# Three score banks, single maxima, a diagonal image for the maximum rows and shorter value groups in a gated cross-attention and expert kernel

### What is the reference?

```python
x = x + tanh(g_xattn) * attention(layernorm(x), ctx, ctx)   # x (32, 56, 128), ctx (32, 1500, 96), 16 heads of 8
x = x + tanh(g_ffn) * experts(layernorm(x))                 # 8 experts, 128 -> 512 -> 128, exact gelu, top 2 gates
# attention: softmax((q @ Wq + bq) (ctx @ Wk + bk)^T / sqrt(8)) (ctx @ Wv + bv) @ Wo + bo
```

### What does the change do?

The eight PSUM banks are dealt anew: three for score units and three for single maximum tiles instead of two and two pairs. A score unit waits for the exponential of unit u - 3; a maximum job is one tile of 128 by 500, and waits for the reduction of the third before it. The negated maxima are multiplied on VectorE into a diagonal image of 128 columns for each tile, and one matmul with a stationary operand of ones gives the row. The front and the table of steps are new: 15 single maxima come before the loop. Values are weighted for six units at a time. SyncE copies the first keys in two parts rather than three and issues the expert weights behind all keys. Seven instead of five expert groups of the first tokens lie in the loop; the second tokens' groups use the three score banks. Some small tiles share the memory of others that are no longer in use.

```diff
...
-    GROUP = 12
+    GROUP = 6
...
-    PAIRS_OF_MAX = [(m, m + 2, g, g + 1) for g in range(NG) for m in range(0, MH, 2)]
-    FIRST_PAIRS = len(PAIRS_OF_MAX)
-    PAIRS_OF_MAX += [(MH, MH + 2, g, g + 1) for g in range(NG)] + [(MT - 1, MT, 0, 2), (MT - 1, MT, 2, NG)]
-    NP = len(PAIRS_OF_MAX)
...
-    FRONT = [("key", 0, 2), ("max", 0, 0), ("select",), ("max", 0, 1), ("value", 0, 0), ("max", 0, 2),
-             ("value", 0, 1), ("max", 0, 3), ("value", 0, 2), ("key", 1, 0), ("max", 0, 4),
-             ("key", 1, 1), ("max", 0, 5), ("key", 1, 2), ("row", 0, 0)]
...
-    OWN_STEPS = (0, 1, 3, 4, 5)
-    NEXT_STEPS = (9, 11, 13, 15, 17, 19, 21, 23)
-    LATE_STEPS = (1, 3, 5)
-    ROW_STEPS = (22, 8)
-    KEY_STEPS = (10, 14, 16)
-    VALUE_STEPS = {0: (2, 4, 7), 1: (2, 4, 20), 2: (10, 16, 20)}
-    ACC_STEP, HEADS_STEP, PROJECT_STEP, TOKENS_STEP = 3, 6, 8, 14
+    MAXES = [(m, g) for g in range(NG) for m in range(MH)]
+    FIRST_MAXES = len(MAXES)
+    MAXES += [(m, g) for g in range(NG) for m in range(MH, MT)]
+    NM = len(MAXES)
+    BANKS = 3
...
+    FRONT = [("key", 0, 2), ("max", 0, 0), ("select",), ("max", 0, 1), ("max", 0, 2), ("value", 0, 0),
+             ("max", 0, 3), ("max", 0, 4), ("value", 0, 1), ("max", 0, 5), ("max", 0, 6), ("value", 0, 2),
+             ("max", 0, 7), ("max", 0, 8), ("key", 1, 0), ("max", 0, 9), ("max", 0, 10), ("key", 1, 1),
+             ("max", 0, 11), ("key", 1, 2), ("max", 0, 12), ("max", 0, 13), ("row", 0, 0), ("value", 1, 0),
+             ("max", 0, 14)]
...
+    FRONT_MAXES = 15
+
+    SPREAD = (5, 6, 7, 8, 10, 11, 12, 13, 15, 16, 17, 18, 19, 21, 22, 23)
+    MAX_STEPS = {0: (0, 1, 2, 3, 4, 5, 6, 7, 8, 10, 11, 12, 13, 15, 16, 17, 18, 19, 21, 22, 23),
+                 1: (0, 1, 2, 3, 4) + SPREAD, 2: (0, 1, 2, 3, 4) + SPREAD, 3: (0, 1, 2, 3, 4, 5, 6)}
+    ROW_LAG = 2
+    KEY_STEPS = (9, 14, 20)
+    VALUE_STEPS = {0: (None, 2, 6), 1: (2, 5, 11), 2: (9, 14, 20)}
+    ACC_STEP, HEADS_STEP, PROJECT_STEP, TOKENS_STEP = 3, 5, 7, 13
     LOGITS_STEP, GATES_STEP, BIAS_STEP = 3, 18, 20
-    HIDDEN_STEPS = (7, 10, 13, 16, 21)
+    HIDDEN_STEPS = (7, 9, 11, 14, 17, 20, 23)
...
-        scores_ps = psum("scores_ps", [P, 2, 512])
-        prep_ps = psum("prep_ps", [P, 4, 512])
+        scores_ps = psum("scores_ps", [P, BANKS, 512])
+        prep_ps = psum("prep_ps", [P, BANKS, 512])
...
-        neg_max = sb("neg_max", [P, MT, P - SR], F32R)
-        ident_r = sb("ident_r", [P, P], F32R)
+        neg_max = sb("neg_max", [P, MT])
+        max_diag = sb("max_diag", [P, MH, P], F32R)
+        ones_r = sb("ones_r", [P, P], F32R)
...
-            for g in range(NG):
+            for g, tiles in ((0, slice(0, GT)), (NG - 1, slice(GT, KT))):
                 sp.wait_ge(k_l_ready, g + 1)
                 for quad in range(QUADS // 2):
-                    copy_key_rows(0, quad, slice(GT * g, GT * g + GT), k_part_copied[g])
+                    copy_key_rows(0, quad, tiles, k_part_copied[g > 0])
             load_ctx(2)
             for quad in range(QUADS // 2, QUADS):
                 copy_key_rows(0, quad, slice(0, KT), k_copied[0][1])
 
             copy_keys(1)
             load_ctx(3)
+            copy_keys(2)
+            copy_keys(3)
             for n in range(4):
                 load_weights(W1, w1, n, w1_loaded)
-            copy_keys(2)
...
             def max_job(b, i):
-                m0, m1, g0, g1 = PAIRS_OF_MAX[i]
-                if b >= 1 and i in (0, FIRST_PAIRS):
-
-                    dve.wait_ge(neg_max_ready, 2 * b - (i == 0))
-                dve.wait_ge(max_scored, NP * b + i + 1)
-                part = part_max[:, m0:m1, g0] if m1 - m0 == 2 else part_max[:, m0, g0:g1]
-                nc.vector.reduce_max(part, max_banks(b, i)[:, :, 0:CK], AX_X).then_inc(max_reduced, 1)
-                if i in (FIRST_PAIRS - 1, NP - 1):
-                    negate_max(b, i == NP - 1)
-
-            def negate_max(b, n):
+                m, g = MAXES[i]
+                dve.wait_ge(max_scored, NM * b + i + 1)
+                nc.vector.reduce_max(part_max[:, m, g:g + 1], max_bank(b, i)[:, 0:CK], AX_X).then_inc(max_reduced, 1)
+                if i in (FIRST_MAXES - 1, NM - 1):
+                    spread_maxima(b, int(i == NM - 1))
+
+            def spread_maxima(b, n):
 
                 first, end = ((0, MH), (MH, MT))[n]
-                dve.wait_ge(max_reduced, NP * b + (FIRST_PAIRS, NP)[n])
-                if b >= 1:
-
-                    dve.wait_ge(max_transposed, 2 * b + n - 1)
-                else:
-                    dve.wait_ge(neg_zeros_ready, 1)
-                nc.vector.tensor_reduce(neg_max[:, first:end, 0], part_max[:, first:end], AX_X, ALU.max, negate=True
+                dve.wait_ge(max_reduced, NM * b + (FIRST_MAXES, NM)[n])
+                nc.vector.tensor_reduce(neg_max[:, first:end], part_max[:, first:end], AX_X, ALU.max, negate=True
                                         ).then_inc(neg_max_ready, 1)
+                dve.wait_ge(neg_max_ready, 2 * b + n + 1)
+                if b or n:
+                    dve.wait_ge(max_transposed, 2 * b + n)
+                nc.vector.tensor_tensor(
+                    max_diag[:, 0:end - first],
+                    neg_max[:, first:end].rearrange("p (m a) -> p m a", a=1).to_broadcast([P, end - first, P]),
+                    ident.rearrange("p (a r) -> p a r", a=1).to_broadcast([P, end - first, P]),
+                    ALU.mult).then_inc(diag_ready, 1)
...
-                if NP * b + i >= 2:
-                    pe.wait_ge(max_reduced, NP * b + i - 1)
-                banks = max_banks(b, i)
-                for k, (m, g) in enumerate((m, g) for m in range(m0, m1) for g in range(g0, g1)):
-                    last = mm(banks[:, k, 0:CK], q_h[b % 2][:].rearrange("p h q -> p (h q)")[:, m * P:(m + 1) * P],
-                              key_h[b % 2][:, GT * g:GT * g + GT], start=True, stop=True)
-                last.then_inc(max_scored, 1)
+                        pe.wait_ge(k_h_ready, NG * (b - 1) + g + 1)
+                if NM * b + i >= BANKS:
+                    pe.wait_ge(max_reduced, NM * b + i - BANKS + 1)
+                mm(max_bank(b, i)[:, 0:CK], q_h[b % 2][:].rearrange("p h q -> p (h q)")[:, m * P:(m + 1) * P],
+                   key_h[b % 2][:, GT * g:GT * g + GT], start=True, stop=True).then_inc(max_scored, 1)
 
             def row_job(b, n):
                 bank = claim(("row", b, n))
-                pe.wait_ge(neg_max_ready, 2 * b + n + 1)
+                pe.wait_ge(diag_ready, 2 * b + n + 1)
                 if b == n == 0:
-                    pe.wait_ge(ident_ready, 1)
-                first, end = ((0, MH), (MH, MT))[n]
-                for m in range(first, end):
-                    last = mm(bank[0:P - SR, (m - first) * P:(m - first + 1) * P], neg_max[:, m], ident_r[:],
-                              start=True, stop=True)
-                last.then_inc(max_transposed, 1)
+                    pe.wait_ge(ones_r_ready, 1)
+                width = (MH, MT - MH)[n] * P
+                mm(bank[:, 0:width], ones_r[:], max_diag[:].rearrange("p m r -> p (m r)")[:, 0:width],
+                   start=True, stop=True).then_inc(max_transposed, 1)
...
-                if b == 0 and n == 0 and t % GT == 0:
-                    pe.wait_ge(k_part_copied[t // GT], 16 * 3 * QUADS // 2)
+                if b == 0 and n == 0 and t in (0, GT):
+                    pe.wait_ge(k_part_copied[t > 0], 16 * 3 * QUADS // 2)
...
-                if u >= 2:
-                    pe.wait_ge(exp_done, u - 1)
+                if u < BANKS:
+                    pe.wait_ge(*front_banks_read[u])
+                else:
+                    pe.wait_ge(exp_done, u - BANKS + 1)
                 for g in (2 * n, 2 * n + 1):
-                    last = mm(scores_ps[0:KP, u % 2, (g % 2) * QN:(g % 2 + 1) * QN], keys[0:KS, b % 2, g, t],
+                    last = mm(scores_ps[0:KP, u % BANKS, (g % 2) * QN:(g % 2 + 1) * QN], keys[0:KS, b % 2, g, t],
                               q_quad[b % 2][0:KS, g], start=True, stop=True)
...
-                    if e < 4:
-                        pe.wait_ge(max_reduced, NP * B)
+                    if e < BANKS:
+                        pe.wait_ge(max_reduced, NM * B)
                     else:
-                        pe.wait_ge(hidden_kept, e - 3)
+                        pe.wait_ge(hidden_kept, e - BANKS + 1)
                 else:
-                    if e >= 4 and e % 2:
-                        pe.wait_ge(hidden_kept, NE + (e - 4) // 2 + 1)
-                    elif e >= 4:
-                        pe.wait_ge(gelu_done, NE // 2 + e - 3)
-                    elif e >= 2:
-                        pe.wait_ge(summed, e + 1)
+                    if e >= BANKS and (e - BANKS) % 2:
+                        pe.wait_ge(hidden_kept, NE + (e - BANKS) // 2 + 1)
+                    elif e >= BANKS:
+                        pe.wait_ge(gelu_done, NE // 2 + e - BANKS + 1)
...
```

(104 more changed lines are left out.)

24 lines of the change are left out of this document (8 added, 16 removed).

### What did one profiled run look like?

One profiled execution on the slowest core, in us unless ns is written; L12 is line 12 of the kernel. 1 busy time (PEld: TensorE's weight loads), 2 busy tenths in 40 slices (PEclk: granted clock), 3 DMA queues, 4 the chain that ended last, 5 costly groups with the idle time before them and its releaser, 6 DMA issues.

```text
span 147.4 us, 3745 instructions; the slowest of 8 cores (142.5 to 147.4 us)
## 1 busy us (share of the span) xinstructions
PE 132.2 (90%) x1498; PEld 110.4 (75%) x1498; DVE 81.5 (55%) x150; ACT 84.8 (58%) x172; POOL 55.6 (38%) x74
## 2 busy tenths in 40 slices
PE   6989959876998989999997999998989999999990
PEld 3338729855876976879775978786877999999990
DVE  5627777752279273377474667636722355675430
ACT  3186437793288489588476557755737862247200
POOL 4239899497379504969900200004000002400000
PEclk9999999996899999999999999999999999999999
DMA  4864448999999999991989000000000000000000
GB/s 104 213 183 96 104 103 188 202 241 241 237 237 306 269 219 239 230 371 69 211 204 204 21 4 2 0 4 0 0 4 0 4 0 0 4 0 16 0 0 22
DMA packets 5632, 16.77 MB, mean 114 GB/s; under 512 B 1327, under 2 KB 2956, under 8 KB 5614
## 3 DMA queue, kind: packets, MB, share of 16 engines
q1 hardware_dynamic: 5326, 16.25, 45.2%
q10 hardware_dynamic: 288, 0.27, 0.6%
HBM read 7.15 MB, written 0.11 MB: 49 GB/s over the span
## 4 chain that ended last, share of the span: by engine, by line
PE 63%; SPq 10%; ACT 6%; DVE 6%; DMA 6%; issue 5%; POOL 1%; ACTq 0%; POOLq 0%
PE pv_ps L1111 14%; PE scores_ps L1098 11%; PE prep_ps L1199 10%; SPq L418 9%; PE prep_ps L1183 7%; DMA keys<-key_h 6%; PE prep_ps L1041 5%; DVE part_max L756 5%; ACT prob_all L701 4%; PE misc_ps L1063 4%; PE misc_ps L1206 3%; PE scores_ps L1183 2%; ACT q_quad L637 1%; PE pv_ps L1012 1%; PE misc_ps L1018 1%
## 5 line engine op out<-in xcount | busy, mean ns | idle before, releaser
L756 DVE TENSOR_REDUCE part_max<-prep_ps 128x2 f32<-128x1000 f32 (+1 forms) x44 | 50.1, 1151 | 31.2 <-PE prep_ps L1041 30.6
L701 ACT ACTIVATE prob_all<-scores_ps 125x448 f32<-125x448 f32 x96 | 49.3, 546 | 21.9 <-PE scores_ps L1098 18.9
L1098 PE MATMUL scores_ps<-q_quad,keys 97*125 97x224 f32 x192 | 40.2, 297 | 6.3 <-ACT prob_all L701 3.1
L1098 PEld LDWEIGHTS scores_ps<-q_quad,keys 97*125 97x125 f32 x192 | 30.4, 187 | 16.6 <-ACT prob_all L701 6.1
L1041 PE MATMUL prep_ps<-key_h,q_h 128*128 128x500 f32 x84 | 27.7, 407 | 0.4 <-DVE q_h L921 0.4
L1111 PE MATMUL pv_ps<-prob_all,val_gelu 125*17 125x112 f32 x768 | 21.5, 271 | 0.0
L1111 PEld LDWEIGHTS pv_ps<-prob_all,val_gelu 125*17 125x17 f32 x768 | 19.2, 102 | 1.3 <-issue 0.2
L537 POOL TENSOR_TENSOR key_l<-key_full,key_h 128x500 fp32r<-128x500 f32 x12 | 15.0, 1254 | 3.3 <-ACT key_full L629 2.6
L1041 PEld LDWEIGHTS prep_ps<-key_h,q_h 128*128 128x128 f32 x84 | 13.0, 191 | 2.1 <-DVE q_h L921 1.2
L1183 PE MATMUL prep_ps<-x2T,w 128*128 128x112 f32 x96 | 12.7, 276 | 0.5 <-DVE part_max L756 0.5
L474 POOL TENSOR_TENSOR var_eps<-mean_var,ln_eps_c 112x1 f32<-112x1 f32 (+1 forms) x3 | 0.6, 191 | 31.7 <-DVE mean_var L742 31.7
(11 more groups left out here) (121 smaller groups left out, 145.8 us busy)
## 6 DMA issues: line engine op xcount, KB each, us to landing
keys<-key_h SPq DMA_DIRECT2D x28, 187.5 KB, 6.3
w<-W_dram SPq DMA_DIRECT2D x8, 512.0 KB, 8.9
keys<-key_l SPq DMA_DIRECT2D x14, 187.5 KB, 6.1
ctx_gelu<-ctxT_dram SPq DMA_DIRECT2D x3, 562.5 KB, 8.1
keys<-key_h SPq DMA_DIRECT2D x12, 62.5 KB, 2.0
ctx_gelu<-ctxT_dram SPq DMA_DIRECT2D x3, 187.5 KB, 4.3
keys<-key_l SPq DMA_DIRECT2D x6, 62.5 KB, 2.0
later<-later_dram SPq DMA_DIRECT2D x1, 249.0 KB, 5.9
```

The source lines that it names most:

```text
L701: nc.scalar.activation(prob_of(u), scores_ps[0:KP, u % 2, 0:HALF], ACT.Exp, scale=SCALE).then_inc(exp_done, 1)
L756: nc.vector.reduce_max(part, max_banks(b, i)[:, :, 0:CK], AX_X).then_inc(max_reduced, 1)
L1098: last = mm(scores_ps[0:KP, u % 2, (g % 2) * QN:(g % 2 + 1) * QN], keys[0:KS, b % 2, g, t], q_quad[b % 2][0:KS, g], start=True, stop=True)
```

### How long did it take before?

| | before |
|---|---|
| time, median of 3 runs | 149.82 us (149.14 to 150.83) |
| profiled execution: span of its slowest core, first to last instruction | 147.4 us (cores 142.5 to 147.4) |
| busy in that span | TensorE 132.2, its weight loads 110.4, ScalarE 84.8, VectorE 81.5, GpSimd 55.6 us |
| chain that ended last, by engine | TensorE 63%, SyncE's queue 10%, ScalarE 6%, VectorE 6%, DMA 6%, issue 5% |
| score units, line 1098 | 40.2 us busy in 192 matmuls |
| first-pass maxima on VectorE, line 756 | 50.1 us busy in 44 reductions |
| exponentials on ScalarE, line 701 | 49.3 us busy in 96 |
| granted TensorE clock, by core | 0.965 to 1.000 of full speed |

### What happened to the run time?

Change in run time: -4.1%.

The changed kernel takes 142.62 us (median of 4 runs, 142.4 to 144.2) where the kernel before takes 149.48 us beside it (148.94 to 150.83). The ratio is 0.9592 with a 95% interval of 0.9541 to 0.9642, so it is faster by about 4%. Some executions of a kernel come out slower, with a lower granted clock on several cores: ratios here compare the faster executions alone, while times are medians of all. The profiled execution took 142.4 us and its slowest core's span is 140.2 us, against 147.4 us before.

What follows compares the result with a forecast made beforehand. TensorE was taken to bound the kernel from the first score unit to the last value group. Terms: 149.8 + 1 (front) - 2.5 (waits) - 1.2 (row) - 1 (clock) = 146.1; predicted 146.2 us, between 142.8 and 150.0.

Steps and rivals of the forecast that it cites:

- The waits of the loop: TensorE idles 4.6 us in three loop stretches; a third score bank and shorter value groups take away about half, 2.5 us.
- The sign of the row: Row of maxima as one matmul instead of three or four: saves about 0.15 us eight times, 1.2 us.
- The cost of the front: Before the loop, more VectorE work starts the first score unit about 2 us later; half comes back, cost about 1 us.
- The clock: Idle at 34 us, then a slow value group while the clock row fell to 0.6; less dip gains about 1 us.
- VectorE's images: Eight diagonal images at about 0.6 us each, another 5 us of VectorE work; in the loop it fits into idle time.
- its single maxima: 84 single maxima on VectorE, 672 ns each against 1199 for a pair: some 6 us more, fitting into the loop's idle time.
- The strongest way to the other side: Front's longer VectorE chain and singles TensorE awaits each step cost 2 us more than they give: 152 us; slower 0.14.
- The tail: The kernel's end: only moves two hidden groups into the loop, so it gains nothing.

### Why was the prediction right in its direction, and what it had wrong?

The forecast was 146.2 us (142.8 to 150.0; its terms add up to 146.1), 3.6 us less than the 149.8 of before, most of it by TensorE's waits in the loop. Measured side by side it was 142.62 against 149.48 us; the ratio of 0.9592 on 149.8 is 143.7 us, a gain of 6.1 us and 1.7 times the one forecast. The main cause is one that was named: with a third score bank TensorE no longer waits for ScalarE ahead of a score unit; 3.1 us of its score matmuls' idle time ended with an exponential before, none after. With score units waiting two exponentials deep again and all else as changed, the kernel took 149.98 us, and cores at full clock 6.5 us more. The value groups of half the length are needed too, but in the changed kernel not for that wait: with groups of twelve it took 149.1 us, though the score units' share of TensorE stayed at 21.9 us; what grew were the gaps ahead of the rows of maxima, from 4.3 to 8.4 us, and the number of cores that fell to half clock. With both undone it took 156.73 us.

- **The waits of the loop were mis-sized, and by the wrong measure.** The forecast took TensorE's idle time in three stretches, 4.6 us, and about half of it, 2.5 us, as the gain of the third bank and the shorter groups. Idle time is 4.4 us in the same stretches of the changed kernel. What fell is the time that score units take on TensorE, gaps and busy time together: from 33.9 to 22.1 us on a core at full clock. Idle time misses a part of it, since a matmul that begins behind a gap counts as busy for longer: such score matmuls added 0.36 us each, those close behind another about 0.11. Undoing the third bank's slack brought the score units back to 29.3 us and cost 6.5 us on such a core (140.0 against 146.5 us); groups of six alone, put into the kernel before, brought them from 33.9 to 31.2 us.
- **The sign of the row was wrong.** One matmul instead of four was to save 1.2 us. It takes 0.47 us against 0.40, and TensorE waits for the diagonal image on VectorE ahead of it: the gaps before the eight rows grew from 1.4 to 4.3 us. With the row made as before and all else as changed, the kernel took 139.76 us, 2.9 us less. The forecast counted the images as VectorE's work that fits into its idle time; the work fits, but it stands between the last maximum and the row.
- **The cost of the front was about right, as far as the traces show.** It was put at 1 us, with the first score unit 2 us later. The first exponential begins at 23.9 us against 21.9 on core 6, and 1.5 us later in the mean of the eight cores; the thirteenth, the first that needs the key copies of the second half of the heads, begins at 34.4 against 32.6 us, with six units' values more done by then. As forecast, the wait for those copies, 1 to 2 us on four of eight cores, is gone. The new order of transfers isn't needed for most of that: with the old order one core of eight waited, for 0.3 us, and the time was 143.64 us. No run put the front back alone.
- **The clock was mis-sized.** 1 us was set down for one dip to half clock behind the wait for keys. In the kernel before, the slowest core lies 3 to 4 us above the cores with full clock (146.0 and 147.0 against 142.8 and 143.2 us, medians); in the changed kernel 0.45 us (140.45 against 140.0). So about half of the gain on the slowest core is that it is no longer slower than the others. In every trace of these kernels a stretch at half clock ahead of the last output follows a gap in TensorE's work: before, behind the front's two gaps (0.70 and 0.87 us) on two cores, behind the wait for keys on one, behind a gap of 0.94 us at 77 us on three. But other cores of the same executions had the same gaps and kept the full clock, so what decides it on a core stays open, and so does which part of the change keeps the clock up. With groups of twelve in the changed kernel, the gaps ahead of the rows reached 2.2 us, 76 of 88 cores ran stretches at half clock, and the time was 6.5 us longer, of which 1.5 us shows on full-clock cores. The granted clock there goes from 1.00 to 0.50, its lower level of 1.2 GHz. The Trainium skill's page "TensorE: Matmul & The Clock Gate" (section "HAM oscillation — how this bites in real kernels") describes a loop whose waits between bursts of matmuls bring TensorE to its lower clock each time. The traces agree in that half clock came behind gaps; they differ in that gaps of about 1 to 2 us, shorter than the waits of that loop, were followed by it, and not on every core.
- **VectorE's images were sized well, its single maxima too dear.** The eight images took 5.4 us, where 5 were forecast. The singles were to cost 6 us more than the pairs; at 673 ns each they are as long as forecast, but where one follows another closely they overlap: five in a row take 3.02 us, about 0.6 each, half of a pair's 1199 ns. So VectorE was busy with maxima for 52.7 us against 50.1, 2.6 us more, and in all for 90.5 against 81.5. Apart from each other two singles take 1346 ns, 147 ns more than a pair. The Trainium skill's page "VectorE: DVE Perf Modes" (section "The TRN2 errata — SBUF-src ops pay a fixed extra latency per instruction") lists 120 fixed cycles at 0.96 GHz for a VectorE operation from PSUM to SBUF, beside a part that grows with its size: by that an estimate of 125 ns an instruction. The 147 ns here are near it.
- **The strongest way to the other side didn't come, but the costs were large.** Singles and the longer front were to cost 2 us more than they give. On a core at full clock rows, maxima and the rest took 9.6 us more of TensorE's time (3.7, 2.4 and 3.5), against 11.7 us that the score units gave back. With groups of six alone put into the kernel before, such cores are at 140.75 us: all the rest of the change gains 0.75 us there, and with the row made as before it gains 3.4 us (137.3 us).
- **The tail was rightly put at nothing.** From the last value group to the end core 6 took 27.6 us before and 27.5 us after.

How much of the costs belongs to single maxima and how much to the new table of steps wasn't tried apart, nor a third score bank in the kernel before, where pairs of maxima fill the banks.

### What carries over to other kernels?

Where an engine in order feeds another through a few buffers, read the time that its work takes with the gaps in it, and not its idle share: a TensorE that was 90% busy held 11.7 us in its score units that a third bank and the new steps could take. Before an operation replaces several short ones on the bottleneck, follow the chain in front of it; work on an idle engine still costs when the bottleneck's next job waits for it. And a gap of a microsecond or two can cost a core twice, by itself and by a stretch at half clock that followed it on some cores here, so a slowest-core time is best read core by core, with the clock beside the span.

### What was not expected of the hardware?

Value groups of six take 1.34 us, more than half of the 2.50 us of a group of twelve at full clock: dealt out over the kernel the values cost 20.4 us of TensorE where they cost 19.4, 1 us for eight more groups. The first diagonal image took 1.12 us where later ones of that size took 0.69; GpSimd was at a key product of 1.47 us at the time, which took 1.02 at others. Whether the two slow each other wasn't tested.
